# Value products of a causal attention with the probabilities as the stationary operand

**Trace summary.** One profiled execution on the slowest core, in us unless ns is written; L12 is line 12 of the kernel. 1 busy time (PEld: TensorE's weight loads), 2 busy tenths in 40 slices (PEclk: granted clock), 3 DMA queues, 4 the chain that ended last, 5 costly groups with the idle time before them and its releaser, 6 DMA issues.

```text
span 442.2 us, 10504 instructions
## 1 busy us (share of the span) xinstructions
PE 389.9 (88%) x3222; PEld 343.8 (78%) x3222; DVE 339.2 (77%) x862; ACT 173.1 (39%) x377; POOL 210.3 (48%) x376
## 2 busy tenths in 40 slices
PE   4362987999999999999999999999999999999870
PEld 4352786979798888979797979889897979797850
DVE  5568656788887978888888888797888886876564
ACT  6551334343434334343434343443434353435300
POOL 6265133433646454564646364545456464344314
PEclk9659799999999999999999999999999999999996
DMA  5297862929376784939393948777493939701000
GB/s 148 71 201 117 139 111 75 168 73 144 84 142 108 130 115 118 122 98 156 88 160 81 146 88 146 100 130 110 114 133 92 152 89 156 106 1 33 1 13 24
DMA packets 145828, 47.33 MB, mean 107 GB/s; under 512 B 104349, under 2 KB 142113, under 8 KB 145802
## 3 DMA queue, kind: packets, MB, share of 16 engines
q1 hardware_dynamic: 139898, 42.68, 59.9%
q10 hardware_dynamic: 5184, 2.36, 2.8%
q0 software_dynamic: 720, 1.97, 1.6%
HBM read 30.73 MB, written 14.68 MB: 103 GB/s over the span
## 4 chain that ended last, share of the span: by engine, by line
PE 77%; DVE 7%; issue 5%; SPq 3%; DMA 2%; ACT 2%; ACTq 2%; POOL 1%; DVEq 0%; POOLq 0%
PE ps_pv L967 35%; PE ps_ab L952 6%; PE ps_ab L941 6%; PE ps_m L886 5%; PE ps_m L885 5%; PE ps_m L887 5%; PE ps_ab L924 4%; DVE row_max L743 3%; PE ps_m L898 3%; PE ps_n L988 2%; DMA q_diag<-plain_parts 1%; PE ps_n L1038 1%; DVE inv_den L757 1%; ACTq L590 1%; ACT k_diag L511 1%
## 5 line engine op out<-in xcount | busy, mean ns | idle before, releaser
L967 PE MATMUL ps_pv<-probs,v_diag 128*128 128x192 f32 (+3 forms) x1024 | 187.1, 319 | 1.9 <-ACT probs L555 1.9
L555 ACT ACTIVATE probs<-ps_ab 128x512 f32<-128x512 f32 (+1 forms) x176 | 97.5, 559 | 166.8 <-PE ps_ab L941 160.5
L967 PEld LDWEIGHTS ps_pv<-probs,v_diag 128*128 128x128 f32 x1024 | 145.9, 191 | 7.8 <-ACT probs L555 2.8
L743 DVE TENSOR_REDUCE row_max<-ps_ab 128x2 f32<-128x512 f32 (+3 forms) x176 | 108.9, 632 | 16.0 <-PE ps_ab L952 15.6
L952 PE MATMUL ps_ab<-k_plain,q_diag 128*128 128x192 bf16 (+3 forms) x512 | 64.8, 240 | 0.0
L941 PE MATMUL ps_ab<-q_plain,k_diag 128*128 128x192 bf16 (+3 forms) x512 | 64.7, 234 | 0.0
L924 PE MATMUL ps_ab<-mask_a_bf,ident_bf 128*128 128x128 bf16 (+2 forms) x176 | 44.7, 254 | 20.4 <-DVE row_max L743 10.3
L448 POOL COPY v_diag<-v_rows 64x128 f32<-64x128 f32 x64 | 25.2, 394 | 66.3 <-PE ps_pv L967 44.0
L924 PEld LDWEIGHTS ps_ab<-mask_a_bf,ident_bf 128*128 128x128 bf16 x176 | 17.6, 100 | 33.1 <-DVE row_max L743 18.1
L722 DVE TENSOR_REDUCE y_sel<-ps_m 128x128 f32<-128x1024 f32 x30 | 36.6, 1219 | 7.6 <-PE ps_m L898 7.6
L952 PEld LDWEIGHTS ps_ab<-k_plain,q_diag 128*128 128x128 bf16 x512 | 36.9, 101 | 5.2 <-issue 0.3
(11 more groups left out here) (162 smaller groups left out, 737.1 us busy)
## 6 DMA issues: line engine op xcount, KB each, us to landing
plain_parts<-rot SPq DMA_DIRECT2D x180, 64.0 KB, 2.0
k_plain<-plain_parts SPq DMA_DIRECT2D x16, 384.0 KB, 3.8
q_diag<-plain_parts SPq DMA_DIRECT2D x32, 192.0 KB, 5.0
q_plain<-plain_parts SPq DMA_DIRECT2D x16, 384.0 KB, 6.1
k_diag<-plain_parts SPq DMA_DIRECT2D x32, 192.0 KB, 6.6
x_in<-in_L_attn_x_dram SPq DMA_DIRECT2D x16, 128.0 KB, 5.9
x_res<-in_L_attn_x_dram SPq DMA_DIRECT2D x16, 128.0 KB, 3.0
out_dram<-y_out POOLq DMA_DIRECT2D x15, 128.0 KB, 2.6
```

The lines of the kernel that those rows point to most:

```text
L555: act.activation(probs[:, k % PR, 0:cols], ps_b[k % 2][:, 0:cols], ACT.Exp, scale=SCALE)\
L743: last = dve.tensor_reduce(row_max[:, NBLK - 1 - j, groups[0]:groups[-1] + 1], scores[:, :, col:col + width(j)], AX.X, ALU.max)
L967: mm = pe.matmul(ps_pv[:, g // 4, BLK * j:S], v_diag[q][:, j, 128 * g:128 * g + 128], probs[:, k % PR, col:col + width(j)], start=(j == 0 ...
```

**Starting point.**

- time, median of 3 runs: 445.11 us (445.01 to 445.54)
- span of the profiled execution: 442.2 us
- PE (TensorE matmuls) busy: 389.9 us, 88%
- PEld (TensorE weight loads) busy: 343.8 us, 78%
- DVE (VectorE) busy: 339.2 us, 77%
- ACT (ScalarE) busy: 173.1 us, 39%
- value products, L967, PE: 187.1 us busy, 1024 records, mean 319 ns
- value products, L967, PEld: 145.9 us busy, 1024 records, mean 191 ns
- chain that ended last: PE 77%, DVE 7%, issue 5%
- mean granted TensorE clock: 0.965

**Computes.**

```python
scores = jnp.einsum('bhqd,bhkd->bhqk', q, k) / jnp.sqrt(jnp.float32(HEAD_DIM))   # causal mask added
attn = jax.nn.softmax(scores, axis=-1)
out = jnp.einsum('bhqk,bhkd->bhqd', attn, v)
out = out.transpose(0, 2, 1, 3).reshape(B, S, D_MODEL)
return out @ wo + bo
```

**Change tried.** The operands of the value products change places. A 128x128 tile of probabilities (two heads' 64 keys by 128 queries) is now stationary, and the pair's values with a column of ones per head, 18 columns, are moving (36 columns where one tile serves two key blocks). The results have queries on partitions and take one bank. The score chunks with keys on partitions are cut anew so that each is four full tiles: 10 chunks in place of 11, with 40 score products a sequence in place of 32, and a step has 14 slots in place of 15. The causal cut by VectorE takes place in two whole chunks. In a slot, the score products of both kinds are taken piece by piece in turn, and the four value tiles follow in a row. ScalarE copies the results out in two halves, in slot 9 and in the last slot. VectorE adds the halves that lie apart, takes the reciprocals of 32 columns and scales. As the projection needs features on partitions, TensorE transposes the two tiles in slot 3, ScalarE copies them, and the projection moves from slot 4 to slot 5, with the norm behind it one slot later too.

```diff
-CHUNKS += [((2,), (0, 1, 2, 3)), ((2,), (4, 5, 6, 7)), ((3,), tuple(range(PAIRS)))]
 ...
+B_CHUNKS = [(kind, h) for h in range(2) for kind in ("first", "rest", "last_first", "third", "second")]
+CUT_LATE = [k for k, (kind, _) in enumerate(B_CHUNKS) if kind == "rest"]
+NCH = len(B_CHUNKS)
 B_SLOT, PV_SLOT, SLOTS = 2, 4, NCH + 4
+MID_SLOT = PV_SLOT + NCH // 2
...
+def score_parts(chunk):
+    kind, h = chunk
+    if kind in ("first", "last_first"):
+        g = HALF * h + (0 if kind == "first" else 2)
+        return [(0, g, 0, S, 0), (0, g + 1, 0, S, S)]
+    if kind == "second":
+        return [(1, HALF * h + i, 128, 128, 128 * i) for i in range(HALF)]
+    if kind == "third":
+        return [(2, HALF * h + i, 128, 128, 128 * i) for i in range(HALF)]
+    return [part for i in range(HALF)
+            for part in ((3, HALF * h + i, 192, BLK, 128 * i), (1, HALF * h + i, 64, BLK, 128 * i + BLK))]
...
 # ScalarE
-            def copy_pairs(to, at):
-                act.activation(to[0:64, :], ps_pv[64 * at:64 * at + 64, 0, :], ACT.Copy)
-                return act.activation(to[64:128, :], ps_pv[64 - 64 * at:128 - 64 * at, 1, :], ACT.Copy)
+            def copy_half(c, h):
+                after(act, "pv_ready", c, NCH, NCH // 2 * (h + 1))
+                after(act, "normed", c)
+                cols = slice(HALF * GC * h, HALF * GC * h + HALF * GC)
+                for t in range(2):
+                    at = 64 - 64 * t
+                    act.activation(pv_rest[64:128, t, cols], ps_acc[at:at + 64, 2 + t, :, :].rearrange("p g c -> p (g c)"),
+                                   ACT.Copy)
+                act.activation(pv_main[:, :, cols], ps_acc[:, 0:2, :, :].rearrange("p a g c -> p a (g c)"), ACT.Copy)\
+                    .then_inc(s_["pv_copied"], 1)
...
+                    if slot == 3 and has(d):
+                        after(act, "at_ready", d, 1, 1)
+                        after(act, "y_ready", d)
+                        act.activation(attn_t[:, :], ps_n[:, 0:S], ACT.Copy).then_inc(s_["at_done"], 1)
...
 # VectorE
-                        dve.reciprocal(inv_den[:, 0:128], sums[:, 0:128]).then_inc(s_["den_done"], 1)
-                    if slot == 0 and has(d):
-                        dve.reciprocal(inv_den[:, 128:S], sums[:, 128:S]).then_inc(s_["den_done"], 1)
-                    if slot == 2 and has(d):
...
-                        dve.tensor_tensor(attn[:, :], weighted[:, :], inv_den[:, :], ALU.mult).then_inc(s_["normed"], 1)
+                    if slot == 1 and has(d):
+                        after(dve, "pv_copied", d, 2, 2)
+                        dve.tensor_tensor(pv_main[64:128, :, :], pv_main[64:128, :, :], pv_rest[64:128, :, :], ALU.add)\
+                            .then_inc(s_["joined"], 1)
...
+                        dve.reciprocal(inv_den[:, :], heads[:, :, HD]).then_inc(s_["den_done"], 1)
...
-                    if slot == 4 and has(d):
+                    if slot == 5 and has(d):
                         after(dve, "y_ready", d, 1, 1)
...
-                    if slot == 5 and has(d):
+                    if slot == 6 and has(d):
                         after(dve, "rs1_done", d, 1, 1)
...
 # TensorE
+            def value_tile(k, i, q):
+                kind, h = B_CHUNKS[k]
+                v = v_diag[q][:, :, :, :, :].rearrange("p j g h c -> p j g (h c)")
+                if kind in ("first", "last_first"):
+                    gi = (0 if kind == "first" else 2) + i // 2
+                    to, moving = ps_acc[:, i % 2, gi, :], v[:, 0, HALF * h + gi, :]
+                elif kind == "rest":
+                    to, moving = ps_acc[:, 2:4, i, :], v[:, 1:4:2, HALF * h + i, :]
+                else:
+                    to, moving = ps_acc[:, 1, i, :], v[:, 1 if kind == "second" else 2, HALF * h + i, :]
+                mm = pe.matmul(to, probs[:, k % PR, 128 * i:128 * i + 128], moving,
+                               start=(k % (NCH // 2) == 0 and i == 0), stop=True, skip_group_check=True)
+                if i == 3:
+                    mm.then_inc(s_["pv_ready"], 1)
...
+                    for i in range(4):
+                        if scores:
+                            score_piece(c, k, i, q)
+                        for nth, (t, km) in enumerate(maxima):
+                            maxima_piece(t, km, i, p if t is b else q, nth, len(maxima), is_step(t, 0))
+                    if values and not apart:
+                        value_waits(c, kv)
+                        for i in range(4):
+                            value_tile(kv, i, q)
...
-                        for j, g, col in parts_of(CHUNKS[k]):
-                            mm = pe.matmul(ps_pv[:, g // 4, BLK * j:S], v_diag[q][:, j, 128 * g:128 * g + 128],
-                                           probs[:, k % PR, col:col + width(j)], start=(j == 0 and g == 0),
-                                           stop=(k == NCH - 1), skip_group_check=True)
-                        mm.then_inc(s_["pv_ready"], 1)
...
-                    if slot == 4 and has(d):
+                    if slot == 3 and has(d):
                         after(pe, "normed", d, 1, 1)
                         after(pe, "maxrows_done", b)
                         for t in range(2):
-                            mm = pe.matmul(ps_n[:, 128 * t:128 * t + 128], attn[:, 128 * t:128 * t + 128], wo_in[:, :],
+                            mm = pe.transpose(ps_n[:, 128 * t:128 * t + 128], attn[:, t, :], C("ident"))
+                        mm.then_inc(s_["at_ready"], 1)
+                    if slot == 5 and has(d):
+                        after(pe, "at_done", d, 1, 1)
+                        for t in range(2):
+                            mm = pe.matmul(ps_n[:, 128 * t:128 * t + 128], attn_t[:, 128 * t:128 * t + 128], wo_in[:, :],
                                            start=(t == 0), stop=True, skip_group_check=True)
```

More of the change, by code:

```diff
@@ L43 @@
 SCALE = float(1.0 / np.sqrt(np.float32(HD)))
-V_PITCH = 128 + PH * HD
-V_ROW = PAIRS * V_PITCH
+VC = HD + 1
+GC = PH * VC
+HALF = PAIRS // 2
 CHUNKS = [((0,), (2 * h, 2 * h + 1)) for h in range(4)]
@@ L53 @@
 CHUNKS += [((1,), (2 * h, 2 * h + 1)) for h in range(4)]
-CUT_LATE = [k for k, (blocks, _) in enumerate(CHUNKS) if blocks[0] >= 2]
-NCH = len(CHUNKS)
+NMAX = len(CHUNKS)
+B_CHUNKS = [(kind, h) for h in range(2) for kind in ("first", "rest", "last_first", "third", "second")]
+CUT_LATE = [k for k, (kind, _) in enumerate(B_CHUNKS) if kind == "rest"]
+NCH = len(B_CHUNKS)
 B_SLOT, PV_SLOT, SLOTS = 2, 4, NCH + 4
+MID_SLOT = PV_SLOT + NCH // 2
 EARLY = 2
@@ L156, in layer_kernel @@
         max_rows = sb("max_rows", [2 * MAX_ROWS, S], bf)
-        v_diag = [sb(f"v_diag{p}", [128, NBLK, V_ROW]) for p in range(2)]
+        v_diag = [sb(f"v_diag{p}", [128, NBLK, PAIRS, PH, VC]) for p in range(2)]
         k_diag = [sb(f"k_diag{p}", [128, PAIRS, NBLK, PH, BLK], bf) for p in range(2)]
         q_plain = [sb(f"q_plain{p}", [128, PAIRS, S], bf) for p in range(2)]
-        weighted, sums = sb("weighted", [128, S]), sb("sums", [128, S])
-        inv_den = sb("inv_den", [128, S])
-        attn = sb("attn", [128, S])
+        pv_main, pv_rest = sb("pv_main", [128, 2, PAIRS * GC]), sb("pv_rest", [128, 2, PAIRS * GC])
+        inv_den = sb("inv_den", [128, 2 * H])
+        attn, attn_t = sb("attn", [128, 2, 128]), sb("attn_t", [128, S])
         x_res, x_bias = sb("x_res", [128, 2, 128]), sb("x_bias", [128, 2, 128])
@@ L182, in layer_kernel @@
         ps_a, ps_b = [ps_ab[:, i, :] for i in range(2)], [ps_ab[:, i, :] for i in range(2, 4)]
-        ps_pv = pb("ps_pv", [128, 2, S])
+        ps_pv = pb("ps_pv", [128, 512])
+        ps_acc = ps_pv[:, 0:4 * HALF * GC].rearrange("p (a g c) -> p a g c", a=4, g=HALF)
         ps_m = pb("ps_m", [128, 2, 512])
@@ L357, in step @@
                         sp.wait_ge(s_["start_pool"], 1 + 2 * a)
-                    after(sp, "a_ready", a - 2, NCH, NCH)
+                    after(sp, "a_ready", a - 2, NMAX, NMAX)
                     sp.dma_start(k_plain[q][0:SCORE_ROWS, :, :], kp.rearrange("h d t g x -> (h d t) g x"))\
@@ L445, in step @@
                         for hl in range(PH):
-                            dst = v_diag[p][BLK * hl:BLK * hl + BLK, jj:NBLK:2, :].rearrange("p t (g c) -> p t g c", c=V_PITCH)
+                            dst = v_diag[p][BLK * hl:BLK * hl + BLK, jj:NBLK:2, :, hl, 0:HD]
                             src = v_rows[BLK * jj:BLK * jj + BLK, :, :].rearrange("p t (g c) -> p t g c", g=PAIRS)
-                            last = pool.tensor_copy(dst[:, :, :, HD * hl:HD * hl + HD], src[:, :, :, HD * hl:HD * hl + HD])
+                            last = pool.tensor_copy(dst, src[:, :, :, HD * hl:HD * hl + HD])
                     last.then_inc(s_["v_done"], 1)
                     after(pool, "v_done", b, 1, 1)
-                    after(pool, "a_taken", b, NCH, NCH)
+                    after(pool, "a_taken", b, NMAX, NMAX)
                     after(pool, "ex_ready", b)
@@ L489, in step @@
```

(117 more changed lines are left out.)

3 lines of the change are left out of this document (2 added, 1 removed).

**Outcome.** The kernel now needs 9.7% more time.

The changed kernel takes 490.76 us (median of 4 executions, 485.62 to 503.31) against 445.33 us (445.01 to 446.93). Without its slowest execution, which had the lowest granted clock (0.835), it takes 1.097 times the time before, with a 95% interval of 1.088 to 1.105. The profiled execution has a span of 490.0 us against 442.2.

What follows compares the result with a forecast made beforehand. TensorE was taken to bound the kernel, 88% busy. Saving 0.5 us of its work and 0.2 us of waiting, less 0.3 us charged, gave about 0.4 us for each of 16 sequences: 6 us less, 439 us, range 430 to 449.

Steps and rivals of the forecast that it cites:

- the pace of the records counts: TensorE in steady steps: record pace, not length, sets the time; below 128 columns the float32 weight load sets 0.11 us.
- the value products would shrink from 9.8 to 8.8 us a step: TensorE's value products: 64 records of four widths replaced by 80 with 18 or 36 columns, 1.0 us less a step.
- The transposes: TensorE, two transposes added before the projection: they give back about 0.25 us a step.
- The score products: TensorE, eight more score products a sequence: they give back 0.15 to 0.2 us a step.
- TensorE's own work: TensorE's net saving after transposes and added score products: some 0.5 us a step.
- all at the loading pace: 80 x 0.11 = 8.8 us: The 80 new value records, 18 or 36 columns, each taking 0.11 us as set by the weight load.
- a chain that does not fit before a slot: Strongest way to slower: transposes, copy, projection, norm, next transposes miss slot 7; over 1 us a step, near 452 us; slower 0.24.
- 0.3 us a step had been charged: Projection one slot later, norm behind it in two slots instead of three: a charge of 0.3 us a step.
- a part of the 0.90 us wait at the head of a step would come back: Head of a step, TensorE waiting 0.90 us for row maxima behind VectorE's reciprocals: 0.2 us expected back.
- VectorE's addition, reciprocal and scaling: VectorE: these replace two reciprocals of 0.94 us and take perhaps 1.0 us together.
- the waits for VectorE: Rival from the experiments: TensorE's new waits at the head of a step lower the clock; no chance given.
- The row of four tiles: Rival from the experiments: taking four narrow value tiles in a row lowers the clock; no chance given.

**Why the prediction was wrong.**

The main cause of the loss is TensorE's clock. The change lets the value products stream 18 or 36 columns a record in place of 64 to 256, and with that the granted clock fell from 0.965 to 0.866 in the mean: it stood at 1.2 in place of 2.4 GHz for four stretches of 17 to 31 us. 45 of the 47.8 us that the profiled span grew lie in the five steps that such a stretch touches. With 72 columns a record, and products, weight loads and order as in the changed kernel, the clock stayed at 0.966 and the kernel took 454.9 us in place of 490.8. The kernel before, with nothing done to it but its value products cut to 18 columns, took 491.7 us at a clock of 0.837.

Point by point:

- The prediction said that the pace of the records counts, and that records below 128 columns are paced by their weight loads at 0.11 us. That was right at the full clock: 0.107 us with 18 columns and 0.11 with 72. The Trainium skill, "TensorE: Matmul & The Clock Gate", section "LDWEIGHTS (loading the stationary operand)", gives a load time of the columns over 1.2, which by an estimate is 107 ns for 128 columns. The pace in the trace agrees at the full clock, and not at the low one, where it was 0.196 us.
- That the value products would shrink from 9.8 to 8.8 us a step was right in size: 9.41 to 8.46 us, while the clock was full. The transposes cost 0.27 us (0.25 forecast). The score products cost 0.5 us more in place of 0.15 to 0.2, since those for the row maxima, which did not change in number, also rose, by 0.23 us, when both kinds were taken in turn. TensorE's own work fell by 0.2 us a step and not by 0.5. (The 23.3 us taken for a step is a mean with the shorter last steps; a steady one took 24.0.)
- The step that failed is the multiplication for the 80 value records of a step, "all at the loading pace: 80 x 0.11 = 8.8 us". The 0.11 us was read off records that stood among wide products, and was taken as a property of the record. It is that only as long as the clock is granted. At the low clock the record took 0.196 us, and the other TensorE products of the stretch slowed with it. The prediction named a path to slower, but a different one, a chain that does not fit before a slot. That did not happen: in four steps at the full clock TensorE waited neither for the projection nor for the norm, for which 0.3 us a step had been charged. The prediction gave the clock no price and no chance, though the profile's page has a row for it.
- The busy share could not have warned: 88% in both kernels, and 10.00 of 10.00 us between 250 and 260 us, at a granted clock of 0.50. The Trainium skill, "Trainium Kernel Development and Optimization", section "Performance Expectations", calls matmul busy time a bad metric of the distance to roofline, as matmuls are pipelined; this trace agrees.
- That a part of the 0.90 us wait at the head of a step would come back was wrong. The 0.90 us is the idle time of the weight loads; between the matmul records it was 0.62. VectorE's addition, reciprocal and scaling take 0.46 + 0.35 + 0.48 = 1.29 us (1.0 forecast), less than two reciprocals and a product; but of those one reciprocal ran while TensorE was in the experts' products, and all three new ones stand in a row in front of row maxima and transposes. TensorE's waits rose from 0.62 to 1.45 us a step. So at the full clock, too, the change gave 24.6 us a step in place of 24.0: no gain to win even without the fall of the clock. With 72 columns, when the transposes were moved one slot later, the wait for the scaled results turned into a longer one for row maxima (1.13 us in place of 0.72), and the step stayed at 24.69 us.

Rivals for the clock: the waits for VectorE are not what brings it down alone, since with 72 columns they were there (1.30 us a step, in place of 1.45 in the changed kernel) and the clock stayed up. Nor does a fall need one: in the kernel before with 18 columns the clock fell once after 12.6 us in which TensorE was busy without a gap (and 0.07 us of idle time behind them). The row of four tiles is not the cause either: with the tiles set apart between the score products the clock was 0.867 to 0.923 and the time 467 to 490 us. What stays open is how much the waits add to narrow products. In the changed kernel the first three falls of the steady steps came 1.0 to 2.6 us behind a wait of 0.8 us for the cut, and the runs do not part the two: with the transposes one slot later the narrow kernel ran at 0.804 to 0.899, but TensorE then waited 1.16 us for row maxima. With 36 columns the times reached from 457.9 to 498.1 us, which settles no dose.

**What to carry to other kernels.**

When a change makes the moving operand of many products narrow, so that weight loads set the pace, look at the granted clock beside the record pace: here a saving of 1 us a step in records was paid with up to 12.7 us in a step where the clock was low. Before swapping operands, cut the moving columns of the existing kernel as a trial and read the clock row; widening them with columns that cost little time (8.7 in place of 8.5 us a step here) tells the same from the other side. A wait of TensorE that ends with a chain of VectorE work was not shortened here by moving the instruction that waits; the next one that needed VectorE inherited it.

**What the runs showed of the hardware.**

- The granted clock stayed at half for some 24 us of uninterrupted records (245.8 to 269.7 us) with narrow value products in them, and came back during products with 512 columns. A fall does not need a wait of TensorE shortly before it: in the kernel before with 18 columns one came near 87.4 us, after 12.6 us without a gap and 0.07 us of idle time.
- The weight loads slow with the clock: those of the value products took 0.191 us each in four steps at the full clock and 0.333 us between 247 and 268 us, at the low one; the records that they pace took 0.107 and 0.196 us.
- Taking work away cost time: 1,152 streamed columns a sequence in place of 10,240, in the kernel before, made it 45 us slower (491.7 against 446.8 us, medians of the same chip).
